# Turned rows fetched on ScalarE's queue, and the early shared products placed between ranks and table

### What is the reference?

```python
xn = layernorm(x)                               # 4096 tokens, 256 wide
weights, idx = gate(xn)                         # 2 of 16 experts for each token
h = silu(xn @ We1[e] + be1[e]) * (xn @ We3[e] + be3[e])   # 128 wide, e in idx
y = sum(weights * (h @ We2[e] + be2[e]))
z = silu(xn @ ws1 + bs1) * (xn @ ws3 + bs3) @ ws2 + bs2   # shared: 2 x 128 wide
x = x + y + z
```

### What does the change do?

`EARLY_UPS` goes from three to two. Both early products (block 0, halves 0 and 1) are made in `route` between ranks and table, with their evictions on ScalarE there; none is made in front of the tiles, and the third is the first of the tail, ahead of the wait for the last tile's eviction. The fetches of the turned rows of blocks 2 to 7 leave SyncE's queue for ScalarE's: that of block 2 stands behind the weights of the first two tiles, those of blocks 3 to 7 each behind the silu of the second half of the block whose buffer they fill. The order of the gates on VectorE and of the up and down products on TensorE in the tail is adapted.

```diff
-RING, X_BUFS, PICK_BUFS, XT_BUFS, EARLY_UPS = 4, 23, 3, 2, 3
+RING, X_BUFS, PICK_BUFS, XT_BUFS, EARLY_UPS = 4, 23, 3, 2, 2
@@ route, scalar
-            act.wait_ge(up_rdy, 1)
-            keep(nc, W, saved, psum, 0)
+            for n in range(EARLY_UPS):
+                act.wait_ge(up_rdy, n + 1)
+                keep(nc, W, saved, psum, n)
@@ route, tensor
-            shared_product(nc, W, XT, psum, 0).then_inc(up_rdy, 1)
+            for n in range(EARLY_UPS):
+                shared_product(nc, W, XT, psum, n).then_inc(up_rdy, 1)
@@ mixture, sync
             for j in range(BLOCKS):
-                if j + XT_BUFS < BLOCKS:
-                    sp.wait_ge(up_rdy, (j + 1) * SHARED - 1)
-                    sp.dma_start(XT[:, :, j % XT_BUFS, :], turned[:, :, j + XT_BUFS, :]).then_inc(XT_in[j + XT_BUFS], 16)
                 sp.wait_ge(both_rdy, BT * (j + 1))
                 sp.dma_start(out_rows[j // BPB, j % BPB], X[:, j * BT:(j + 1) * BT, :]).then_inc(out_done, 16)
@@ mixture, scalar
             take(0, 0)
             take(1, 1)
-            for n in range(1, EARLY_UPS):
-                act.wait_ge(up_rdy, n)
-                keep(nc, W, saved, psum, n).then_inc(saved_rdy, 1)
+            act.dma_start(XT[:, :, 0, :], turned[:, :, XT_BUFS, :]).then_inc(XT_in[XT_BUFS], 16)
...
             for n in range(EARLY_UPS, BLOCKS * SHARED):
                 s = n % SHARED
-                act.wait_ge(up_rdy, n)
+                act.wait_ge(up_rdy, n - EARLY_UPS + 1)
                 act.wait_ge(gated_rdy, n - 1)
                 nc.scalar.activation(act1[:, s, :], psum[:, 2 + 2 * s, :], ACT.Silu,
                                      bias=W[:, s, AT_B1:AT_B1 + 1]).then_inc(silu_rdy, 1)
+                j = n // SHARED + XT_BUFS
+                if s == SHARED - 1 and j < BLOCKS:
+                    act.dma_start(XT[:, :, j % XT_BUFS, :], turned[:, :, j, :]).then_inc(XT_in[j], 16)
@@ mixture, vector
-                    if n:
-                        dve.wait_ge(saved_rdy, n)
...
+            gated(2)
             gated(3)
             for j in range(BLOCKS):
...
-                if 2 * j + 4 < BLOCKS * SHARED:
-                    gated(2 * j + 4)
+                if j and 2 * j + 3 < BLOCKS * SHARED:
+                    gated(2 * j + 3)
                 dve.wait_ge(fetched[j], 16 * BT * TOP)
...
-                if 2 * j + 5 < BLOCKS * SHARED:
-                    gated(2 * j + 5)
+                if 2 * j + 4 < BLOCKS * SHARED:
+                    gated(2 * j + 4)
@@ mixture, tensor
-            for n in range(1, EARLY_UPS):
-                shared_up(n)
-            pe.wait_ge(saved_rdy, EARLY_UPS - 1)
             transpose(0)
             transpose(1)
...
+            shared_up(2)
             pe.wait_ge(ys_rdy, E_TILES + RING)
             shared_up(3)
-            shared_up(4)
             shared_down(0)
             shared_down(1)
-            shared_up(5)
-            shared_down(2)
-            shared_down(3)
-            shared_up(6)
-            for n in range(4, BLOCKS * SHARED):
+            shared_up(4)
+            for n in range(2, BLOCKS * SHARED):
                 shared_down(n)
                 if n + 3 < BLOCKS * SHARED:
                     shared_up(n + 3)
```

More of the change, by code:

```diff
@@ L1505, in mixture @@
         picked = picks.rearrange("p (j n t d) -> p j n t d", n=TOP, t=BT, d=DIM)
-        out_done, saved_rdy = sem("c_out_done"), sem("c_saved_rdy")
+        out_done = sem("c_out_done")
         up_rdy, silu_rdy, gated_rdy, down_rdy, y_used = (
```

### What did one profiled run look like?

How to read it: one execution, slowest core, us unless ns; L and a number is a source line. 1 busy time by engine, 2 the same in 40 slices (tenths; PEclk the granted TensorE clock), 3 DMA queues, 4 the chain that set the end, 5 groups by cost and what they waited for, 6 DMA issues and landing times. The chain is left out here.

```text
span 1475.5 us, 26467 instructions
## 1 busy us (share of the span) xinstructions
PE 1254.9 (85%) x9969; PEld 536.0 (36%) x9969; DVE 680.1 (46%) x1476; ACT 1182.7 (80%) x1428; POOL 204.6 (14%) x257
## 2 busy tenths in 40 slices
PE   4448999999898999889899999999987459999776
PEld 2213333233232332233333223333322337887443
DVE  4636336424716345563522642323253665665335
ACT  2358999999999999999999999999997057886000
POOL 2300000100100001000000010000000017763342
PEclk9768999999999999999999999999999579999888
DMA  5466242523604503261422353033002245664333
GB/s 148 148 180 180 68 119 73 144 72 86 173 1 102 142 15 116 82 191 51 123 58 58 86 129 86 29 73 98 32 1 97 68 165 162 186 167 140 105 123 100
DMA packets 76521, 154.04 MB, mean 104 GB/s; under 512 B 23008, under 2 KB 42736, under 8 KB 73904
## 3 DMA queue, kind: packets, MB, share of 16 engines
q1 hardware_dynamic: 55616, 105.48, 26.0%
q0 software_dynamic: 16096, 45.84, 11.0%
q10 hardware_dynamic: 4688, 1.06, 0.3%
HBM read 108.28 MB, written 54.53 MB: 110 GB/s over the span
## 5 line engine op out<-in xcount | busy, mean ns | idle before, releaser
L758 ACT ACTIVATE a_probs<-psum 128x1024 f32<-128x1024 f32 x1088 | 1017.1, 1045 | 25.8 <-PE psum L1124 16.6
L1149 PE MATMUL psum<-a_probs,V 128*32 128x512 f32 (+3 forms) x5120 | 582.7, 541 | 9.9 <-DVE a_probs L802 4.8
L1124 PE MATMUL psum<-q_rows,k_rows 32*128 32x512 f32 (+3 forms) x2560 | 277.5, 448 | 81.1 <-ACT a_probs L758 68.0
L802 DVE TENSOR_TENSOR a_probs<-a_probs,a_cap 128x1024 f32<-128x1024 f32 (+1 forms) x160 | 161.6, 1012 | 331.0 <-ACT a_probs L758 330.1
L1124 PEld LDWEIGHTS psum<-q_rows,k_rows 32*128 32x128 f32 x2560 | 116.3, 183 | 360.0 <-ACT a_probs L758 274.9
L1149 PEld LDWEIGHTS psum<-a_probs,V 128*32 128x32 f32 x5120 | 111.7, 108 | 166.5 <-issue 128.5
L1465 PE MATMUL psum<-XT,W 128*128 128x512 f32 x128 | 72.1, 717 | 25.7 <-DMA XT<-xn_turned 21.7
L701 POOL DMA_DIRECT2D q_parts<-p_outq x40 | 21.1, 536 | 523.3 <-DVEq L942 523.1
L1693 PE MATMUL psum<-e_xsT,e_wt 128*128 128x128 f32 x640 | 87.5, 280 | 2.6 <-issue 1.4
L1566 ACT COPY e_wt<-W 128x770 f32 x80 | 66.8, 835 | 24.1 <-DVE e_ys L1625 15.7
L1599 ACT ACTIVATE c_act<-psum,W 128x512 f32<-128x512 f32 x13 | 8.9, 688 | 96.2 <-PE psum L1465 96.2
(11 more groups left out here) (206 smaller groups left out, 998.3 us busy)
## 6 DMA issues: line engine op xcount, KB each, us to landing
q_rows<-q_parts SPq DMA_DIRECT2D x256, 64.0 KB, 2.8
k_rows<-k_parts SPq DMA_DIRECT2D x64, 256.0 KB, 5.2
q_parts<-p_outq POOLq DMA_DIRECT2D x56, 256.0 KB, 4.1
k_rows<-k_parts SPq DMA_DIRECT2D x64, 192.0 KB, 3.9
sorted_y<-x SPq DMA_DIRECT2D x20, 512.0 KB, 4.9
sorted_y<-e_ys SPq DMA_DIRECT2D x80, 128.0 KB
k_rows<-k_parts SPq DMA_DIRECT2D x64, 128.0 KB, 2.5
X<-x SPq DMA_DIRECT2D x8, 512.0 KB, 11.3
```

Source lines behind the costliest of these rows:

```text
L758: nc.scalar.activation(probs[:, u % P_BUFS], psum[:, s * 2:s * 2 + 2, :], ACT.Exp, scale=SCALE).then_inc(exp_rdy, 1)
L802: done = nc.vector.tensor_tensor(squares, squares, cap[:, None, None, :].to_broadcast([P, REP, len(pieces), P]), ALU.min)
L1124: done = nc.tensor.matmul(out[:, at_:at_ + BLK - lo], k_rows[TILE_ROWS[head], i * P:(i + 1) * P], q_rows[TILE_ROWS[head], lo:BLK], start=( ...
L1149: done = nc.tensor.matmul(psum[head * VC:(head + 1) * VC, ACC, lo:BLK], V4[:, b * QT + i, k, V_AT[h]:V_AT[h] + VC], probs[:, u % P_BUFS, h ...
```

### How fast was the old version?

| what | value |
|---|---|
| time, median of three runs | 1477.33 us (1468.94 to 1479.17) |
| the profiled execution: its time, its span | 1477.69 us, 1475.5 us |
| granted TensorE clock, whole span | 0.951 |
| busy: TensorE, VectorE, ScalarE, GpSimd | 1254.9, 680.1, 1182.7, 204.6 us |
| 1230 to 1400 us (tiles and start of the tail): TensorE busy, clock | 157.43 of 170 us, 0.98 |
| 1393 to 1444 us (three blocks of the tail): TensorE busy, clock | 38.49 of 51 us, 0.80 |
| six fetches of turned rows in the tail: first issue, last issue, landing after | 1358.7, 1444.4, 4.7 us (median) |
| TensorE's waits for turned rows in the tail | 21.7 us in 6 |
| the tail's VectorE and GpSimd busy, 1410 to 1427 us | 5.88, 7.58 us |

### Faster or slower?

Run time went down by 2.4%.

The changed kernel takes 1439.57 us (median of four runs, 1438.60 to 1439.83) against 1476.15 us for the kernel before beside it (four runs): a ratio of 0.9758, 95% interval 0.9721 to 0.9794, so 36.6 us less. The profiled execution took 1438.6 us, its span is 1436.4 us, and the granted clock over the span is 0.959 (0.951 before).

The account below looks back on a forecast made before the run. The tail was taken as bound by a one-block chain, its fetch queued behind the store, period 17.4 us. About 30 us there plus 8 ahead of the tiles, 38 to 39 us less, gave 1438.5 us, range 1431 to 1449.

Parts of the forecast that it names:

- The cause: Tail: the next fetch is queued behind the store of the block before, so the period is 17.4 us.
- the rows would land a whole product ahead: Tail: with the fetch issued after the silu, rows land before TensorE asks; the six waits (21.7 us) go.
- The tail's size: Tail: 21.7 us of waits and some 12 us go, early product gives 3.5 back; about 30 us less.
- The clock: Tail: with TensorE no longer idle its clock stays up, taking 2 to 3 us from five blocks' slow product.
- The front of the tiles: Ahead of the tiles: they could start near 1213 us, first transpose was held until 1221.1; 6 to 8 us less.
- The routing: Routing: the product moved there fits into TensorE's 9.32 us of idleness.
- The other side: Tail period stays at 17 us, tiles begin no earlier: about 1481 us; chances given: within 1% 0.04, slower 0.01.

### Why the prediction's time was right, and its cause only half right

The prediction gave 1438.5 us, faster for nearly certain, and the kernel took 1439.57. The sum came out; one of its reasons did not, and its two terms missed in opposite directions. The sum took 30 us for the tail and 8 us for the front of the tiles, the top of its own 6 to 8; the trace has 32.4 and 4.3. That the sum, 38 us, lies within 2 us of the 36.7 measured there is in part luck.

**The cause.** The kernel gained 36.6 us because a closed loop in the tail was opened: fetch of turned rows, product, down product, gate on VectorE, weighted sums, store, and only then the next fetch, once a block, 17 us long. The prediction said that the period was long because the fetch was queued behind the store. That step failed, for the place behind the store does not make the period long by itself: with the fetches of blocks 3 to 7 put back behind the stores and the new order of the gates kept, the kernel took 1441.6 us. With the old order of the gates and the fetches left on ScalarE it took 1439.9, and only with both put back 1474.5 (before 1475.6 in the same comparison). Each of the two moves is enough alone, and the other is then worth 2 us at most: the fetch's new place takes the store out of the loop, and the new order of the gates stretches the way round over two blocks, 21.9 us, so 10.9 us a block where TensorE's own work takes 10.3. The prediction also said that with the fetch issued after the silu the rows would land a whole product ahead, and that held: the rows fetched at 1390.5 us landed 4.2 us later, and TensorE came to them at 1402.5. The store was late because the sums stood behind a gate whose product waited for the very fetch that the store before had held up. The chain of waits of the kernel before had shown that gate: from a fetch (4.59 us) over the first product (6.40), a down product (1.74), the gate (`c_hid`, 0.75), the sums (3.27) and the store (0.37) to the next fetch it is 17.4 us. The prediction read the chain's two ends and not its middle.

ScalarE's queue as such counts for little: with the fetches issued by SyncE behind the stores and the new order of the gates the kernel was within about 2 us of the change. The Trainium skill, page "DMA: Bandwidth & Descriptors", section "Issuing engines are not separate DMA queues", says that transfers started by different engines run on the same 16 DMA engines, and that another issuer saves only issue time. That run agrees.

**The tail's size.** Predicted: 21.7 us of waits and some 12 us of slow products, less 3.5 us for the product that moved into the tail, about 30 us. The trace has 32.4 us from the last down product of the tiles to the end. The waits went altogether. The slow products were worth a little more than put: products follow each other every 3.43 us in the chain, although a row shows 3.60, so the five of 5.40 to 6.40 us (30.1 us in all) were 12.9 us over. With the moved product at 3.4 us these make 31.2; of the other 1.2 us, 0.5 is a wait for the last tile's eviction at the start of the tail, which the moved product now covers, and the rest was not followed.

**The clock.** The prediction said that the product behind the wait is slow because the clock falls while TensorE idles. That held: with the waits of the old kernel filled by unused products the rows still landed 4.7 to 4.8 us after their fetch, the granted clock in the loop rose from 0.80 to 1.00, the product took 3.70 us in place of 5.40 to 6.40, and the kernel took 1465.7 against 1475.6 us. The profile's 0.80 is the mean of a stretch that mixes the two levels, 1.2 and 2.4 GHz. The Trainium skill, page "TensorE: Matmul & The Clock Gate", section "HAM oscillation — how this bites in real kernels", tells of such a loop, in which each group of products starts at the low clock after a wait for data. This case agrees, with 2 to 3 us for each wait of about 4 us.

**The front of the tiles.** Predicted 6 to 8 us less, and put at 8 in the sum; the trace has 4.3, and this is the term that was too large. The first transpose came where it was expected, 3.0 us after the first gather, but the products of tile 0 stand behind the transposes of tile 1, whose gather landed 4.3 us after its issue with the early fetch of block 2 beside it. With that fetch moved behind the first four tiles the gather landed after 2.8 us and the products began 1.5 us sooner after the first gather; by the last tile nothing of this was left. Then the first two tiles' products ran 1.9 us each at the low clock (granted clock 0.50, so the lower of the two levels), where 1.16 and 1.06 us stood in the kernel before, whose TensorE had just worked through two shared products: of 6.84 us won at the first product 5.1 were left at the first down product. Within the tiles 0.8 us more went; the waits view has two waits for stored rows there, 2.4 us, that the kernel before did not have. That these two account for the 0.8 us was not tried. Three kernels with the same front, which differ from the changed one in the tail alone, have one such wait of 1.0 to 1.3 us and take as long within the tiles as the kernel before (132.5 to 132.7 us), so the 0.8 us may belong to this one execution.

**The routing.** The second early product was to fit into TensorE's 9.32 us of idleness ahead of the table. It did: 5.43 us of idleness were left and the way to the first gather stayed at 34.9 us.

**The other side.** A tail still bound at 17 us by the gathers, with a time of 1481 us, did not come: eight gathers of 1.25 us fit into the block's 10.3 us, and TensorE was busy 17.00 of 17 us.

### What carries over to other kernels?

Follow the chain of waits once round to where it started. Where it passes the same kinds of work once a block, write down every link, for a wait that an engine's own program order adds is one too; undoing any single link can be enough, as either of two did here, and a second one then brings little (2 us at most here). Add up first what way round is left: here one of the two left 10.9 us a block, just over TensorE's own 10.3. Count a wait of TensorE together with the product behind it: here a wait of about 4 us cost 6 to 7.

### What was not expected of the hardware?

Four unused matrix multiplications a block, 3.6 us together, made the old kernel 9.9 us faster, since the clock of the product behind them stayed up; the wait left was still 0.8 us and did not lower it. And one 512 KB fetch issued beside the first gathers moved the landing of a 128 KB gather from 2.8 to 4.3 us, though by the last tile nothing of this wait was left.
